# Set-up work of a two-layer block moved into the stages that run before its use

## What was changed

The stages for modulation, feed-forward weights and layer 1's attention weights are gone as blocks of their own.

- Attention of layer 0 issues its own loads on two queues: c, wmod and the identity, x of the first sequence, rope tables, the rest of x and wo on SyncE's; wk, wv, wq on ScalarE's. It makes the shift and scale columns first. The gates are made on 8 partitions and spread by four items "G" in steps -4 to -1. Splitting the weights is an item "WS" in step -6.
- The feed-forward weights of both layers are loaded at the end of step 61 ("FL") into an arena shared with rope's buffers and wq's, quantized in twenty items "FQ" over steps 62 to 65, and transposed by four items "FT" in steps 65 and 66.
- The first feed-forward gets thirteen small jobs through ps_h (places B, C, A of a step), which make layer 1's modulation and its attention weights; POOL builds the position bias there.

```diff
+        if s == -6:
+            slots[4].append(("WS",))
+        if -4 <= s < 0:
+            slots[7].append(("G", s + 4))
+        if s == PAIRS * B - 3:
+            slots[7].append(("FL",))
+        if PAIRS * B - 2 <= s < PAIRS * B + 2:
+            for n in range(5):
+                f, k = divmod((s - (PAIRS * B - 2)) * 5 + n, 10)
+                slots[n + 2].append(("FQ", f, k))
+        if s >= PAIRS * B + 1:
+            f = s - (PAIRS * B + 1)
+            slots[7].extend([("FT", f, 0), ("FT", f, 1)])
...
+            x_in = dram["x"].rearrange("b (t p) d -> p (b t) d", p=128)
+            for dst, src in ((c_sb, dram["c"]), (wmod, dram["wmod"]), (ident[:], dram["ident"])):
+                sp.dma_start(dst, src).then_inc(ld_mod, 16)
+            sp.dma_start(x_sb[:, 0:QT, :], x_in[:, 0:QT, :]).then_inc(ld_x0, 16)
+            for dst, src in ((cossin[:, 0, :], dram["cos"]), (cossin[:, 1, :], dram["sin"])):
+                sp.dma_start(dst, src).then_inc(ld_rope, 16)
+            sp.dma_start(x_sb[:, QT:TILES, :], x_in[:, QT:TILES, :]).then_inc(ld_rest, 16)
...
+                elif kind == "G":
+                    pe.wait_ge(mod8_ok, 1)
+                    pe.wait_ge(chosen_ok, 1)
+                    for u in range(2):
+                        last = nc.tensor.matmul(ps_m[:, n % 2, u, :], chosen[:, 2 * it[1] + u, :],
+                                                mod8.rearrange("p k d -> p (k d)"), start=True, stop=True)
...
+            prepared = {(0, "A"): ("cT",), (1, "B"): ("modT",), (1, "C"): ("m8",), (1, "A"): ("qkv",),
+                        (2, "B"): ("gates",), (2, "A"): ("bc", 0)}
+            for b in range(1, B):
+                prepared[3 + (b - 1) // 3, "BCA"[(b - 1) % 3]] = ("bc", b)
...
             for i in STEPS:
                 if has(i):
                     gate_up(i, 1)
+                prepare(i, "B")
                 if has(i - 1):
                     turn(i - 1, 0)
                     down(i - 1, 0)
                     turn(i - 1, 1)
                     down(i - 1, 1)
+                prepare(i, "C")
                 if has(i + 1):
+                    ahead = sum(k[0] < i or (k[0] == i and k[1] in "BC") for k in number)
+                    if ahead:
+                        pe.wait_ge(p_read, ahead)
...
                     gate_up(i + 1, 0)
+                    prepare(i, "A")
...
+            ffn=[(t["wg0"], t["wu0"], t["wd0"]), (t["wg1"], t["wu1"], t["wd1"])]))
...
+        ffn(nc, x_sb, mod_bc, ident, *ffn_w[0], "f0",
+            (dram1, modT, mod_bc1, w_all, b_hl, wo_g, bo_hl, bias, grep_a))
+        layer1_attention(nc, x_sb, modT, ident, w_all, b_hl, wo_g, bo_hl, bias, grep_a)
+        ffn(nc, x_sb, mod_bc1, ident, *ffn_w[1], "f1")
```

More of the change, by code:

```diff
@@ L31 @@
 NR = 4
[L35 to L118, removed]
@@ L122 @@
+H1, DH1 = 16, 8
+NBUCK = 32
+NG = 2 * H1
+NW = 3 * D + NG
+HB = B // 2
+BLK, INNER = 16, 352
+FW = 6 * D + INNER
 FIRST, LAST = -7, 66
@@ L212, in sem @@
             return ex.enter_context(nc.semaphore(f"a0_{name}"))
-        wq_hi = sb("wq_hi", [D, 2, H0 * DH0], FP16)
-        wq_lo = sb("wq_lo", [D, 2, H0 * DH0], FP16)
+        arena = sb("arena", [128, 9 * L])
+        rcs = arena[:, 0:4 * L].rearrange("p (r s l) -> p r s l", r=2, s=2)
+        wq_hi = arena[:, 4 * L:6 * L].bitcast(FP16).rearrange("p (s n) -> p s n", s=2)
+        wq_lo = arena[:, 6 * L:8 * L].bitcast(FP16).rearrange("p (s n) -> p s n", s=2)
+        hT = arena[:, 8 * L:9 * L]
+        f_w, f_r, f_m = [], arena[:, 2 * FW:3 * FW], arena[:, 3 * FW:4 * FW]
+        for f in range(2):
+            f_w.append(arena[:, f * FW:(f + 1) * FW])
+        f_sc = sb("f_sc", [128, 3, FW // BLK])
         wk_hi = sb("wk_hi", [D, 2, KV0 * DH0], FP16)
@@ L254, in layer0_attention @@
         wv = probs[:, 0, 1, 0, KV0 * DH0:2 * KV0 * DH0]
+        wmod = probs[:, 0, 2, :, :].rearrange("p h l -> p (h l)")[:, 0:6 * D]
+        chosen = probs[0:B, 0, 3, :, :].rearrange("p h (b m) -> p (h b) m", m=128)
+        c_sb, e_sb, s_sb = (probs[0:B, 1, 0, 0, k * D:(k + 1) * D] for k in range(3))
+        mod8 = probs[0:B, 1, 1, 0, :].rearrange("p (k d) -> p k d", k=4)
+        sgn, mag = (probs[0:B, 1, 2, k, 0:2 * D].rearrange("p (k d) -> p k d", k=2) for k in range(2))
+        cT = probs[:, 1, 3, 0, 0:B]
         p_lo = sb("p_lo", [128, 2, QT, 2, L], FP16)
@@ L263, in layer0_attention @@
         ps_m = psb("ps_m", [128, 2, 2, 512])
-        loaded, ready = sem("loaded"), sem("ready")
+        ld_mod, ld_x0, ld_w, ld_rope, ld_rest, ld_f = (sem(n) for n in ("ldm", "ldx0", "ldw", "ldr", "ldx", "ldf"))
+        ready, exped, silu_ok, tr_ok, ct_ok, mt_ok, m8_full = (
+            sem(n) for n in ("ready", "exped", "silu", "tr", "ct", "mt", "m8f"))
+        modT_ok, mod8_ok, chosen_ok, chain, f_quant = (sem(n) for n in ("modt", "mod8", "chosen", "chain", "fq"))
         swapped, w_hi_done = sem("swapped"), sem("whi")
@@ L381, in item @@
                                  nmT[:, p % 2, :]).then_inc(m_sent[p % 2], 16)
+                elif kind == "FL":
+                    t.ropes(rope_sum, len(rope), 1)
+                    t.jobs(full, job[("A", B * PAIRS - 1)], 1)
+                    for f, names in enumerate(dram["ffn"]):
+                        for a, name in enumerate(names[0:2]):
+                            sp.dma_start(f_w[f][:, 3 * a * D:(3 * a + 2) * D].rearrange("p (t k) -> p t k", k=D),
+                                         name[0:256, :].rearrange("(t p) k -> p t k", p=128)).then_inc(ld_f, 16)
+                            sp.dma_start(f_w[f][0:96, (3 * a + 2) * D:(3 * a + 3) * D],
+                                         name[256:INNER, :]).then_inc(ld_f, 16)
+                        sp.dma_start(f_w[f][:, 6 * D:FW], names[2]).then_inc(ld_f, 16)
             run(sp, item)
@@ L385, in _ @@
         def _(pe):
-            pe.wait_ge(loaded, 96)
+            pe.wait_ge(silu_ok, 1)
+            nc.tensor.transpose(ps_o[:, 0, 0:B], s_sb, ident[0:B, 0:B]).then_inc(tr_ok, 1)
+            pe.wait_ge(ct_ok, 1)
+            for j in range(2):
+                last = nc.tensor.matmul(ps_o[:, 1, j * B:(j + 1) * B], wmod[:, j * D:(j + 1) * D], cT,
+                                        start=True, stop=True)
+            last.then_inc(mt_ok, 1)
+            nc.tensor.matmul(ps_s[0:B, 0, :], cT, wmod[:, 2 * D:6 * D], start=True, stop=True).then_inc(m8_full, 1)
             pe.wait_ge(ready, 5)
-            pe.wait_ge(swapped, 1)
             def item(t, it):
@@ L479, in item @@
                                                     wo[:, j, :], start=(j == 0), stop=(j == PAIRS - 1))
+                elif kind == "G":
[4 more added lines that the diff above has]
+                                                mod8.rearrange("p k d -> p (k d)"), start=True, stop=True)
+                elif kind == "FT":
+                    f, part = it[1:]
+                    pe.wait_ge(f_quant, f + 1)
+                    for k, (k0, rows) in enumerate(K_TILES):
+                        if part == 0:
+                            for a in range(2):
+                                last = nc.tensor.transpose(ps_m[:, n % 2, a, k0:k0 + rows],
+                                                           f_w[f][0:rows, (3 * a + k) * D:(3 * a + k + 1) * D],
+                                                           ident[0:rows, 0:rows])
+                        else:
+                            last = nc.tensor.transpose(bank[0:rows, k * D:(k + 1) * D],
+                                                       f_w[f][:, 6 * D + k0:6 * D + k0 + rows], ident[:])
                 if n is not None:
@@ L537, in item @@
                     nc.scalar.activation(oT[:, j, :], bank, ACT.Copy).then_inc(free[n % 2], 1)
+                elif kind == "G":
+                    nc.scalar.activation(mod_bc[:, 2 * it[1]:2 * it[1] + 2, :, :].rearrange("p b k d -> p b (k d)"),
+                                         ps_m[:, n % 2, :, :], ACT.Copy).then_inc(free[n % 2], 1)
+                elif kind == "FT":
+                    w_gu, w_dn = ffn_w[it[1]]
+                    if it[2] == 0:
+                        nc.scalar.activation(w_gu[:].rearrange("p (a n) -> p a n", a=2), ps_m[:, n % 2, :, 0:INNER],
+                                             ACT.Copy).then_inc(free[n % 2], 1)
+                    else:
+                        for k, (k0, rows) in enumerate(K_TILES):
+                            last = nc.scalar.activation(w_dn[0:rows, k, :], bank[0:rows, k * D:(k + 1) * D], ACT.Copy)
+                        last.then_inc(free[n % 2], 1)
             run(act, item)
@@ L552, in _, with link @@
-            nc.vector.drain()
-            for w, heads in ((wq_hi, H0), (wq_lo, H0), (wk_hi, KV0), (wk_lo, KV0)):
-                w4 = w[:].rearrange("p s (h a c) -> p s h a c", h=heads, a=2)
-                for a in range(2):
-                    last = nc.vector.tensor_copy(w4[:, 1, :, a, :], w4[:, 0, :, 1 - a, :])
-            last.then_inc(swapped, 1)
```

(145 more changed lines are left out.)

350 lines of the change are left out of this document (139 added, 211 removed).

## The program it belongs to

```python
x = L0_attn_x                                   # (8, 512, 128) float32
for layer in (0, 1):
    mod = (silu(c) @ wmod).reshape(8, 6, 1, 128)
    sa, ca, ga, sb, cb, gb = (mod[:, k] for k in range(6))
    ga, gb = ((2 * (g >= 0) - 1) * maximum(abs(g), 0.25) for g in (ga, gb))
    x = x + ga * attention(layernorm(x) * (1 + ca) + sa)
    x = x + gb * ffn(layernorm(x) * (1 + cb) + sb)
# attention of layer 0: 16 heads of 64, 4 key/value heads, rope, softmax over 512 keys
# attention of layer 1: 16 heads of 8, softmax over the 8 sequences at each position,
#                       position bias from a table, gated by sigmoid(q @ grep_W.T + grep_b)
# ffn: fq(silu(fq(h) @ fq(w_gate).T) * (fq(h) @ fq(w_up).T)) @ fq(w_down).T
# fq: FP4 quantize and dequantize in blocks of 16 along the last dimension
```

## Baseline

| what | value |
|---|---|
| time, median of 3 runs | 1547.29 us (1547.27 to 1548.33) |
| the profiled execution's own time, and its span | 1553.07 us, 1551.1 us |
| PE, DVE, ACT, POOL busy | 74%, 71%, 39%, 54% |
| granted TensorE clock, mean | 0.862 |
| loads of layer 0's attention issued from | 37.16 us |
| last residual sum of that attention (POOL) starts | 875.36 us |
| quantizing multiply of feed-forward weights (L727) starts | 885.3 us and 1332.7 us |
| second modulation, first load issued | 1094.56 us |
| weights of layer 1's attention, first load issued | 1121.73 us |

### Profiler output for the unedited kernel

One profiled execution on the slowest core, in us unless ns is written; L12 is line 12 of the kernel. 1 busy time (PEld: TensorE's weight loads), 2 busy tenths in 40 slices (PEclk: granted clock), 3 DMA queues, 4 the chain that ended last, 5 costly groups with the idle time before them and its releaser, 6 DMA issues. The chain is left out here.

```text
span 1551.1 us, 29838 instructions
## 1 busy us (share of the span) xinstructions
PE 1149.9 (74%) x10864; PEld 718.6 (46%) x10864; DVE 1105.2 (71%) x1557; ACT 608.0 (39%) x1176; POOL 841.0 (54%) x772
## 2 busy tenths in 40 slices
PE   2388999989999899999999436555448886165554
PEld 1135565645655556556565424333214676133343
DVE  2377978868789588797878458986227775469983
ACT  1134545545455354564546123332124330133331
POOL 0267878869788597987979213331026564023320
PEclk9578999999999899999999858988655898668896
DMA  2221212212121121221211000000000000000001
GB/s 69 74 43 43 43 33 53 43 31 49 34 55 37 24 63 33 53 43 22 63 33 33 15 0 1 0 0 1 14 11 1 1 1 1 14 0 0 1 0 55
DMA packets 48100, 42.17 MB, mean 27 GB/s; under 512 B 7734, under 2 KB 46154, under 8 KB 47946
## 3 DMA queue, kind: packets, MB, share of 16 engines
q1 hardware_dynamic: 47946, 40.14, 11.4%
HBM read 6.42 MB, written 2.10 MB: 5 GB/s over the span
## 5 line engine op out<-in xcount | busy, mean ns | idle before, releaser
L661 POOL TENSOR_TENSOR a_p_lo<-a_probs 128x512 f16<-128x512 f32 x384 | 418.6, 1113 | 29.1 <-ACT a_probs L515 25.3
L515 ACT ACTIVATE a_probs<-a_ps_s 128x512 f32<-128x512 f32 x512 | 304.0, 597 | 327.2 <-PE a_ps_s L447 322.7
L597 DVE TENSOR_REDUCE a_nmx<-a_ps_m 128x2 f32<-128x1024 f32 x256 | 311.0, 1216 | 33.4 <-PE a_ps_m L430 32.6
L463 PE MATMUL a_ps_o<-a_v_hi,a_probs 128*128 128x65 f16 x2048 | 243.0, 196 | 7.6 <-POOL a_p_lo L661 7.6
L464 PE MATMUL a_ps_o<-a_v_lo,a_probs 128*128 128x64 f16 x2048 | 240.3, 194 | 0.0
L465 PE MATMUL a_ps_o<-a_v_hi,a_p_lo 128*128 128x65 f16 x2048 | 240.0, 194 | 0.0
L463 PEld LDWEIGHTS a_ps_o<-a_v_hi,a_probs 128*128 128x128 bf16 x2048 | 189.3, 98 | 79.1 <-issue 48.5
L445 PE MATMUL a_ps_s<-a_qq,a_kk 128*128 128x512 f16 x512 | 198.0, 387 | 10.4 <-issue 6.2
L464 PEld LDWEIGHTS a_ps_o<-a_v_lo,a_probs 128*128 128x128 bf16 x2048 | 191.1, 99 | 25.1 <-issue 1.0
L447 PE MATMUL a_ps_s<-a_qq,a_k_l 65*128 65x512 f16 x512 | 198.6, 388 | 0.0
L465 PEld LDWEIGHTS a_ps_o<-a_v_hi,a_p_lo 128*128 128x128 f16 x2048 | 190.9, 98 | 0.0
(11 more groups left out here) (218 smaller groups left out, 2105.9 us busy)
## 6 DMA issues: line engine op xcount, KB each, us to landing
a_qq<-a_rhi SPq DMA_DIRECT2D x128, 128.0 KB, 2.4
a_qq<-a_rlo SPq DMA_DIRECT2D x128, 64.0 KB, 2.1
a_kk<-a_rhi SPq DMA_DIRECT2D x64, 64.0 KB, 2.0
a_k_l<-a_rlo SPq DMA_DIRECT2D x32, 64.0 KB, 2.0
out_x<-x_sb SPq DMA_DIRECT2D x1, 2048.0 KB, 8.7
a_qq<-a_nmT SPq DMA_DIRECT2D x64, 2.0 KB
m_w<-in_wmod SPq DMA_DIRECT2D x2, 384.0 KB
a_probs<-in_wq SPq DMA_DIRECT2D x1, 512.0 KB, 3.7
```

The lines of the kernel that those rows point to most:

```text
L463: nc.tensor.matmul(out, hi, v_hi[:, b % 2, kt, g, 0:65], start=(kt == 0), stop=False)
L515: nc.scalar.activation(probs[:, p % 2, kt, h, :], ps_s[:, i % 2, :], ACT.Exp, scale=DH0 ** -0.5).then_inc(exp_done, 1)
L597: nc.vector.tensor_reduce(nmx[:, p % 2, i:2 * QT:QT], ps_m[:, n % 2, :, :], axis=X, op=ALU.max, negate=True).then_inc(free[n % 2], 1)
L661: nc.gpsimd.tensor_tensor(p_lo[:, p % 2, kt, h, :], pr, pr.bitcast(BF16)[:, 1:2 * L:2], ALU.subtract).then_inc(lo_pool, 1)
```

## A guess before measuring

The prediction took the change to act only where set-up work runs: 1547.3 - 120 removed + 21 returned = 1448 us, less some 3 us for a warmer TensorE: 1445 us, range 1429 to 1458.

## Measured

New time over old: 0.9419, so faster.

The changed kernel takes 1456.8 us, median of 4 runs (1455.84 to 1460.81), beside 1547.28 us before (1546.82 to 1548.33). The ratio is 0.9419, 95% interval 0.9401 to 0.9437: 90.5 us less.

The account below looks back on a forecast made before the run.

Parts of the forecast that it names:

- The start: Layer 0's attention before its first projection: all loads start at once, first projection near 20.5 us, a gain of 38 us.
- the exponential: In the start of layer 0's attention: put at 6 us, sharing the DMA engines with the projection weights; before at 15.26 us.
- the small chain: The small modulation chain in the start of layer 0's attention: claimed to add about 5 us.
- The seams: Preparations ahead of both feed-forwards and layer 1's attention: claimed to go, for 19, 19 and 44 us.
- The warm-up: Warm-up of the first attention: four gate broadcasts and the gate arithmetic claimed to give back 6 us.
- The tail: Tail of the first attention: some 20 us of VectorE quantizing, in steps without rope or row maximum, charged 3 us.
- The first feed-forward: Thirteen small jobs in a loop where VectorE already waits for the sigmoid: about 0.9 us each, 12 us.
- A warmer TensorE: TensorE after each seam: claimed to be warmer and save some 3 us.
- The steady loop: Steady attention loop: expected unchanged; the slower case was 3 us in each of 64 pair steps, 192 us; slower 0.01.

## Review

### Why the prediction was right in sum, and which terms were off

**Main cause.** The kernel is 90.5 us faster because work that ran alone, between stages that had idle engines, now runs inside them. Undone one at a time, the start costs 31.4 us (1488.24 us), the two preparations of feed-forward weights 28.6 us (1485.36 us) and the preparation for layer 1 31.7 us (1488.54 us), and these add up to 91.7 us.

**The start** was to bring 38 us by starting all loads at once. Right: the first projection starts at 18.92 us and not at 58.54, 39.6 us sooner. Within it the exponential ran at 7.1 us for the 6 expected, and the small chain behind it took 3.6 us for 5.

**The seams** between the stages were to bring 19, 19 and 44 us. Right: the gaps between last sum and next statistics fell from 19.6, 19.5 and 44.6 us to 0.3 or 0.4 us each. The Trainium skill, "Trainium Architecture — The Big Picture", section "Inside one NeuronCore", says that every engine has its own instruction stream and meets the others only through semaphores. The traces agree: with the preparation for layer 1 put into the first feed-forward and ordered there by semaphores, 44.2 us of seam became 15.3 us of added time in that stage.

**The warm-up** of the first attention was charged with 6 us for gate broadcasts. This term was mis-sized: from the first projection to the last row maximum the stage takes 786.4 us for 785.5, 0.9 us more. With the start undone and the broadcasts taken out of the warm-up, the attention from the first projection to its last gate product was 1.2 us shorter.

**The tail** was charged with 3 us for 20 us of quantizing, since VectorE has few items there. This is the step that failed: it costs 11.6 us (32.5 to 44.1 us). VectorE does have room, but takes its instructions in order, and quantizing items of up to 2.0 us stand ahead of items for which TensorE waits: the low half of a softmax tile, or the normalisation of an output. TensorE waited 7.1 us for two such low halves, and behind each wait it ran near the lower level of its clock (granted 0.50 and 0.54, where the kernel before has 1.00 through the whole tail). With the quantizing arithmetic left out the tail was 9.0 us shorter, and the kernel took 1450.5 us. There the same matmuls, at the full clock, were busy 4.4 us less. VectorE's 3.3 us of waiting for the loads was the more visible idle time, but with the loads issued earlier the kernel took 1460.62 us, no measurable gain: the last normalisation came 2.3 us sooner, and a lower granted clock behind it (0.57 for 0.79, then 0.79 for 1.00) took 1.8 us of that back.

**The first feed-forward** was charged with 12 us for thirteen small jobs, at 0.9 us each in a loop where VectorE waits for the sigmoid. The size was close (15.3 us), the place was not, so that the closeness is partly luck: the wait for the sigmoid stayed as it was (17.7 and 18.1 us in the stage) and a new one came, for a square that ScalarE makes of the scaled hidden layer (0.2 to 8.7 us). The jobs that stand ahead of TensorE's transposes of the quantized input hold up ScalarE's copy of these transposes, and the square stands behind that copy in ScalarE's order. VectorE's own busy time grew by another 4.6 us. With these jobs moved to the other two places of the step the stage took 205.7 us for 213.4 and the kernel 1448.87 us.

**A warmer TensorE** was to give 3 us, for which the prediction named no row. The two last stages took 1.6 us less in the trace. Their time goes with the granted clock: attention of layer 1 took 181.1 us at 0.80, 183.9 at 0.77, 185.2 at 0.76 and 190.0 at 0.74, in four kernels with the same instructions there. What sets that clock was not settled, and the first feed-forward ran at a lower one than before (0.75 for 0.78).

**The steady loop** was the way to end slower, by 3 us a step. It did not happen.

The terms give 1451 us from the traces (96.0 us less than 1547.3), 6 us above the 1445 predicted. That they come so close is in part luck: the tail cost 8.6 us and the first feed-forward 3.3 us more than charged, and the warm-up 5.1 us less. The other 6 us up to 1456.8, which is just inside the predicted range (up to 1458), come from no term: the profiled execution of before was 5.8 us above its median. Other executions of that kernel took 1545.83 us at a mean granted clock of 0.873 and 1552.3 at 0.865, and the profiled one took 1553.07 at 0.862; so its excess goes with the clock, but in which stages it lay is open.

### What to carry to other kernels

Set-up work between stages is worth its full serial time when it moves into a stage, less what it does to that stage's waits; price it by the gap from the last use to the first use, not by busy time. Spare time on an engine that takes its instructions in order, as VectorE did here, is only free behind the instructions for which others wait: put the moved item after the last of these in its step, split it small, and look at what every engine does next after the item, not only at the wait that is already in the profile. When one visible wait is taken away, look whether the granted clock or the next instruction in order takes the time back.

### What the runs showed of the hardware

- VectorE and POOL slow each other in the tail. The add of 128x1120 floats took 2.00 us beside POOL's low parts (the low halves of softmax tiles) and 1.33 us without; POOL's took 1.8 us each in the row below (three in 5.46 us) and 1.12 us in the mean. With the quantizing arithmetic left out, POOL's low parts in the tail took 1.1 us each at most (three in 3.29 us). Not every add is slowed alike: the subtraction right behind, still beside POOL, took 1.44 us for 1.33.

```profile
826.09 5.46 POOL L741 TENSOR_TENSOR a_p_lo<-a_probs 128x512 f16<-128x512 f32 x3 [0.19 <-ACT a_probs L508]
```

  The Trainium skill, "SBUF — State Buffer", section "SBUF: two separate sides", says that the two engines share a pair of ports as an exclusive lock, taken also by a VectorE operation with two SBUF inputs. The traces agree in kind for the adds. A quantizing operation with one input (L619, 128x1120) took 1.59 us in the same stretch and 0.74 us later.
- The granted clock of TensorE fell behind its waits in the tail: 0.71 from 813 to 821 us, and 0.50 (1.2 GHz) in the part of it from 817.1 us on, after 2.56 us of waiting for the low part behind the loads. In the kernel before, without such waits, it is 1.00 through the whole tail. A matmul of 128x512 took 0.62 us at 822.33 and 0.38 us at 823.55.
- The issue of a load can take long: with about 4 MB asked for at the start, the issue of the load of the output projection's weights (wo) took 7.06 us on SyncE's queue, and 0.43 us in the kernel before. Nothing waited for that queue here.

```profile
4.75 7.06 SPq L305 DMA_DIRECT2D a_wo<-in_wo  x1
```
